# A fused two-layer cross-attention kernel: orders of their own for the preparation of the first batch and for the last batch

## The chip, the cores and the metric

The kernel runs on one NeuronCore of a Trainium2 chip. The metric is device time in microseconds (us) of one launch, the median of three runs. A profiled execution of the same program gives a trace of every instruction on the engines: TensorE (PE, with its weight loads as PEld), VectorE (DVE), ScalarE (ACT), GpSimd (POOL) and the queue of SyncE (SP), which issues the DMAs.

## What is computed

32 batches of 112 tokens with 320 channels attend, with 20 heads of 16, to 375 context rows of 512 channels, in two layers one after the other. Cut to what matters:

```python
def layer0(x, ctx, mask, ...):            # IP-adapter attention with a semantic term
    q = heads(x @ W_q); text, ip = ctx[:, :-4], ctx[:, -4:]
    p = softmax(q @ heads(text @ W_k).T * scale)
    text_out = p @ heads(text @ W_v)
    sem = l2norm(p @ text) @ l2norm(ip).T
    p_ip = softmax(q @ heads(ip @ W_k_ip).T * scale + 0.5 * sem) * mask
    return (text_out + p_ip @ heads(ip @ W_v_ip)) @ W_out + b + x

def layer1(x, ctx, ...):                  # four separate attentions, summed
    q = heads(x @ to_q_w)
    out = sum(softmax(q @ K_s.T * scale) @ V_s for s in ("txt", "obj", "oth", "ip"))
    return out @ to_out_w + b + x
```

The rows 0 to 77 (txt), 77 to 81 (obj), 81 to 85 (oth) and 85 to 375 (ip) have weights of their own in layer 1.

## The kernel before

**Steps.** The work of a batch is cut into named steps, written down in one hand-made list, `ORDER` (line 61). Each of TensorE, ScalarE, VectorE and GpSimd walks through the list in its own block and does its share of a step; SyncE follows its own sequence of loads and stores, some of which wait for a step. An engine works strictly in the order of its list, so the list sets what stands behind what on every engine. A step with a mark (`cT.0'`) belongs to the next batch: while a batch runs, the context of the next one is prepared.

**The three passes.** Before the loop, `AHEAD` (line 78) is the marked steps of `ORDER` alone: the preparation of batch 0. Then `ORDER` runs 31 times. At the end `LAST` (line 79) is the unmarked steps alone: batch 31, with no next batch to prepare. Both lists were cut out of `ORDER` by the mark.

**The steps that matter here.**
- `xT` transposes x, `q0` and `q1` are the query projections (six matmuls), `qAT`, `qBT` transpose the queries' two halves (high and low part, the low one with the negated maxima).
- `cT.0` to `cT.2` transpose the context in thirds. ScalarE copies `ctx_hi`, VectorE makes `ctx_lo` and frees the bank. `k0`, `v0` (layer 0), `k1`, `v1` (layer 1) are projections of a third of the context, twelve matmuls each; `k1.0txt`, `v1.0txt` are the text rows. `G` is the product of the context with itself, for the norm in the semantic term. `kT0`, `kT1` transpose the keys of a group of four heads.
- `nat0.n`, `nat1.n` compute the scores of head group n with the tokens on the partitions (line 703); VectorE takes their maxima (line 1075). `st0.n`, `st1.n` compute them with the keys on the partitions (line 716); ScalarE takes exponentials (`prob_hi` line 896, `prob` line 898; layer 1 only the latter). All of these share one set of score banks, so each waits for the reader of the one before.
- `quad0`, `pvz0` and `on0` (layer 0) and `pv1`, `on1` (layer 1) make the quadratic form, the values and the transposes of a group's output. `root`, `ipsc`, `sem`, `pipT`, `ipo` are the small softmax of layer 0; then come `attT0`, `out0`, and `xT1` leads to layer 1, `mix1`, `attT1`, `out1` to the store.

**Work banks.** Every step that writes a `work` tile takes one of three PSUM banks in turn, in the order of the list. The class `WorkBanks` counts, from the three lists, which bank a step gets, and how many signals of which engine say that the step three tiles earlier has been emptied (`free`, line 181). TensorE waits for that before it starts a step. Which engine frees a step's bank is in `FREED_BY`: for example VectorE for `cT`, `k0`, `q`, `kT0`, ScalarE for `xT`, `qAT`, `v0`.

**Waits beside the banks.** `v0.0`, `k0.0` and `G.0` wait until `cT.2` is emptied (line 589). `q0` waits for `xT0`, `qAT` for `qA`, a `nat` for the maxima of the group before, `qBT1.1` for all maxima, a `st` for the exponentials of the group before. Before the list, ScalarE and VectorE wait for stores of special rows to DRAM (lines 1160 to 1178).

Of the kernel before, what the change touches and what calls it, by code (L numbers as in the profile page):

```python
# [74 lines left out]
SPECIALS = ["ipT.0"] + [s for n in range(7) for s in (f"ipT.{n + 1}", f"ipk.{n}", f"ipv.{n}")]  # L75
SPECIALS += ["spT0", "ipT.8", "ipk.7", "ipv.7", "spk0", "spv0", "spT1", "ipT.9", "ipk.8", "ipv.8", "spk1", "spv1", "spT2", "ipT.10",
             "ipk.9", "ipv.9", "spk2", "spv2", "ipk.10", "ipv.10", "rnip"]
AHEAD = [s for s in ORDER if s.endswith("'")]
LAST = [s for s in ORDER if not s.endswith("'")]

FREED_BY = {"xT": "act", "q": "dve", "qAT": "act", "qBT": "act", "k1": "dve", "k0": "dve", "v1": "act", "v0": "act",
            "ipsc": "dve", "on0": "act", "on1": "dve", "kT0": "dve", "kT1": "dve", "pipT": "act", "ipo": "dve",
# [130 lines left out]
def cross_attention(nc, ins, out):  # L213
    with ExitStack() as ctx:
# [3 lines left out]
        def sem(name):  # L218
            return ctx.enter_context(nc.semaphore(name))
# [87 lines left out]
        work_full, freed_act, freed_dve = sem("work_full"), sem("freed_act"), sem("freed_dve")  # L307
        banks = WorkBanks(SPECIALS + AHEAD, ORDER, LAST, work_full, {"act": freed_act, "dve": freed_dve})
        special_in = [sem(f"special{s}_in") for s in range(len(SPECIAL))]
# [174 lines left out]
        def _(pool):  # L484
# [38 lines left out]
            def one_round(b, where, order):  # L523
                for step in order:
                    if parse(step)[0] not in CONTEXT:
                        attention(where, b.next() if step.endswith("'") else b, step)

            pool.wait_ge(small_in, 16 * N_SMALL)
            pool.wait_ge(masks_made, 1)
            one_round(Batch(-1), "first", AHEAD)  # L530
            pool.wait_ge(half_made, 1)
            pool.wait_ge(*banks.emptied("first", None, "rnip"))
            root(rnip[:], rnip[:]).then_inc(rnip_done, 1)
            for i in range(B - 1):
                one_round(Batch(i), "loop", ORDER)
            one_round(Batch(B - 1), "last", LAST)


        @block.tensor
        def _(pe):  # L540
# [238 lines left out]
            def one_round(b, where, order):  # L779
                for step in order:  # L780
                    of = b.next() if step.endswith("'") else b
                    (context if parse(step)[0] in CONTEXT else attention)(where, of, step)
# [5 lines left out]
            pe.wait_ge(w_lo_done, len(SPLIT_WEIGHTS))  # L788
            one_round(Batch(-1), "first", AHEAD)
            for i in range(B - 1):  # L790
                one_round(Batch(i), "loop", ORDER)
            one_round(Batch(B - 1), "last", LAST)


        @block.scalar
        def _(act):
# [122 lines left out]
            def one_round(b, where, order):  # L919
                for step in order:  # L920
                    of = b.next() if step.endswith("'") else b
                    (context if parse(step)[0] in CONTEXT else attention)(where, of, step)
# [15 lines left out]
            act.wait_ge(*banks.emptied("first", None, "rnip"))  # L938
            one_round(Batch(-1), "first", AHEAD)
            for i in range(B - 1):  # L940
                one_round(Batch(i), "loop", ORDER)
            one_round(Batch(B - 1), "last", LAST)


        @block.vector
        def _(dve):
            v = nc.vector

            def link(instruction):
                chain.link(dve, instruction)  # L950
# [200 lines left out]
            def one_round(b, where, order):  # L1151
                if where != "first":
                    chain.start(b)
                for step in order:
                    of = b.next() if step.endswith("'") else b
                    (context if parse(step)[0] in CONTEXT else attention)(where, of, step)
# [20 lines left out]
            link(v.memset(qB[:].bitcast(F32), 0.0))  # L1177
            one_round(Batch(-1), "first", AHEAD)
            for i in range(B - 1):
                one_round(Batch(i), "loop", ORDER)  # L1180
            one_round(Batch(B - 1), "last", LAST)

# [23 lines left out]
```

## Time and profile before

| | us |
|---|---|
| median of three runs | 2979.9 |
| the runs | 2976.08 to 2980.81 |
| profiled execution, its own time | 2979.52 |
| span of its trace | 2977.7 |
| TensorE busy | 2816.6 (95%) |
| VectorE busy | 1924.2 (65%) |
| ScalarE busy | 1425.2 (48%) |

The span runs from the first to the last instruction. The steady part, from 300 to 2880 us, has TensorE busy in 2502.59 of 2580.00 us; the rows further down look at the two ends. In the trace a time of a row is us from the start of the span. The granted clock of TensorE is given as a share of 2.4 GHz; 0.50 is 1.2 GHz.

### The profile page before, as it was taken

To read this page: it belongs to the slowest core of one execution; us is meant where nothing else is said; L and a number is where in the kernel's file an instruction comes from. 1 tells how busy PE (TensorE), PEld (TensorE's weight loads), DVE (VectorE), ACT (ScalarE), POOL (GpSimd) and SP (SyncE) were. 2 spreads that over 40 slices of the span, in tenths; PEclk is the share of its full clock that TensorE was granted. 3 is DMA by queue.
4 is the path that set the end of the run, shared out by engine and by line. 5 is a ranking of instruction groups with operands and counts; after the bars stand their busy time and mean duration, and the time that the engine had idled before them with its cause. 6 is when DMAs were issued, how large, how long until landed. Compare 5 with 4: busy or idle time off the path is not lost.

```text
span 2977.7 us, 83101 instructions
## 1 busy us (share of the span) xinstructions
PE 2816.6 (95%) x35288; PEld 2342.1 (79%) x35288; DVE 1924.2 (65%) x4320; ACT 1425.2 (48%) x3570; POOL 226.3 (8%) x173
## 2 busy tenths in 40 slices
PE   4899999999999999999999999999999999999997
PEld 3778888778888778888877788877888887788885
DVE  2266666667666666666666766666666666676664
ACT  2245454454554454545445455445454544545543
POOL 0200000000000000000000000000000000000000
PEclk8999999999999999999999999999999999999997
DMA  7200000000000000000000000000000000000000
GB/s 208 72 14 20 20 20 12 11 18 20 20 20 20 6 18 18 20 20 20 12 11 18 20 20 20 20 6 18 18 20 20 20 13 11 18 20 20 20 8 3
DMA packets 68455, 68.16 MB, mean 23 GB/s; under 512 B 31932, under 2 KB 51100, under 8 KB 68092
## 3 DMA queue, kind: packets, MB, share of 16 engines
q1 hardware_dynamic: 68092, 62.86, 7.2%
q8 instruction: 285, 4.67, 0.7%
q14 instruction: 78, 0.64, 0.1%
HBM read 51.86 MB, written 10.98 MB: 21 GB/s over the span
## 4 chain that ended last, share of the span: by engine, by line
PE 88%; DVE 5%; ACT 3%; DMA 2%; issue 1%; SPq 1%; DVEq 0%; ACTq 0%
PE work L544 51%; PE work L558 9%; PE scores L716 9%; PE heads_out L753 4%; PE heads_out L735 4%; PE scores L703 4%; PE heads_out L741 3%; DVE qB L1075 3%; PE heads_out L757 2%; PE work L767 2%; DMA ip_nat<-in_ctx 2%; ACT V L798 1%; DVE kB L1069 1%; ACT attT L798 1%; DVE part L1126 1%
## 5 line engine op out<-in xcount | busy, mean ns | idle before, releaser
L1075 DVE TENSOR_REDUCE qB<-scores 112x4 fp32r<-112x16 f32 (+3 forms) x800 | 577.2, 773 | 88.8 <-PE scores L703 88.8
L898 ACT ACTIVATE prob<-scores 125x448 f32<-125x448 f32 (+1 forms) x960 | 497.6, 555 | 36.2 <-PE scores L716 34.4
L1092 DVE TENSOR_TENSOR quad<-work,quad 125x448 f32<-125x448 f32 (+1 forms) x480 | 299.9, 625 | 190.6 <-PE work L544 163.4
L544 PE MATMUL work<-prob_hi,Gh 125*125 125x448 f32 (+1 forms) x960 | 373.5, 389 | 0.0
L544 PE MATMUL work<-prob_hi,Gl 125*125 125x448 f32 (+1 forms) x960 | 351.0, 366 | 0.0
L1087 DVE SCALAR_TENSOR_TENSOR quad<-prob,prob_hi 125x448 f32<-125x448 f32 (+1 forms) x480 | 296.3, 617 | 29.1 <-ACT prob L898 27.9
L896 ACT ACTIVATE prob_hi<-scores 125x448 fp32r<-125x448 f32 (+1 forms) x480 | 268.3, 559 | 94.1 <-PE scores L716 94.1
L499 POOL TENSOR_TENSOR t_f<-t_sq,minus_half 112x16 f32<-112x16 f32 x64 | 125.2, 1957 | 2331.2 <-DVE t_sq L1100 2331.2
L716 PE MATMUL scores<-qTA,kA 32*125 32x112 f32 (+1 forms) x3840 | 245.1, 284 | 1.6 <-ACT prob L898 1.6
L798 ACT ACTIVATE khl<-work 125x320 fp32r<-125x320 f32 (+1 forms) x192 | 83.9, 437 | 338.2 <-PE work L544 338.2
L716 PEld LDWEIGHTS scores<-qTA,kA 32*125 32x125 f32 (+1 forms) x3840 | 186.0, 184 | 60.1 <-issue 41.4
L716 PE MATMUL scores<-qTB,kB 32*125 32x112 f32 (+1 forms) x3840 | 229.8, 269 | 0.0
L798 ACT ACTIVATE oT<-heads_out 128x112 f32<-128x112 f32 (+1 forms) x320 | 117.2, 366 | 216.4 <-PE heads_out L741 146.7
L544 PEld LDWEIGHTS work<-prob_hi,Gh 125*125 125x125 f32 (+1 forms) x960 | 176.3, 184 | 36.3 <-issue 5.5
L798 ACT ACTIVATE kA<-work 128x375 fp32r<-128x375 f32 x320 | 152.6, 491 | 108.9 <-PE work L558 107.6
L544 PEld LDWEIGHTS work<-prob_hi,Gl 125*125 125x125 f32 (+1 forms) x960 | 177.4, 185 | 12.8
L716 PEld LDWEIGHTS scores<-qTB,kB 32*125 32x125 f32 (+1 forms) x3840 | 187.5, 185 | 0.0
L1018 DVE SCALAR_TENSOR_TENSOR kB<-work,is_hi,row_of 128x375 fp32r<-128x375 f32 x160 | 93.9, 605 | 126.4 <-ACT kA L798 126.4
L703 PE MATMUL scores<-kA,qTA 32*112 32x376 f32 x1280 | 138.8, 420 | 37.1 <-DVE qB L1075 26.8
L558 PE MATMUL work<-ident,khl 125*128 125x125 f32 x960 | 159.2, 280 | 3.5 <-DVE qB L988 0.7
L988 DVE SCALAR_TENSOR_TENSOR khl<-work,khl 125x320 fp32r<-125x320 f32 (+1 forms) x192 | 93.8, 488 | 95.2 <-ACT khl L798 95.2
L703 PEld LDWEIGHTS scores<-kA,qTA 32*112 32x112 f32 x1280 | 61.6, 169 | 110.2 <-issue 98.9
(213 smaller groups left out, 6364.6 us busy)
## 6 DMA issues: line engine op xcount, KB each, us to landing
ctx_nat<-in_ctx SPq DMA_DIRECT2D x32, 750.0 KB
x_nat<-in_x SPq DMA_DIRECT2D x32, 140.0 KB, 8.5
out<-y_out SPq DMA_DIRECT2D x32, 140.0 KB, 2.0
v_bd<-sp_v_dram SPq DMA_DIRECT2D x32, 100.0 KB
khl<-ip_k_dram SPq DMA_DIRECT2D x32, 100.0 KB
ip_k_dram<-ip_k SPq DMA_DIRECT2D x10, 300.0 KB, 3.2
ip_nat<-in_ctx SPq DMA_DIRECT2D x10, 240.0 KB
V<-ip_v_dram SPq DMA_DIRECT2D x32, 50.0 KB
```

Source lines behind the costliest of these rows:

```text
L499: return nc.gpsimd.tensor_tensor(dst, src, minus_half[:].to_broadcast(src.shape), ALU.pow)
L544: mm = nc.tensor.matmul(dst, lhsT, rhs, start=(n == 0), stop=(n == len(pairs) - 1))
L558: mm = nc.tensor.transpose(dst[0:cols, col:col + rows], src, ident[0:rows, 0:rows])
L703: mm = nc.tensor.matmul(scores[0:S, j, 0:TP], qT[layer][0][mine, n, :], kA[layer][mine, n, :], start=True, stop=True)
L716: mm = nc.tensor.matmul(scores[0:rows, j, c * S:(c + 1) * S], keys[layer][mine, n, c * TC:c * TC + rows], qT[layer][half][mine, n, :], sta ...
L735: nc.tensor.matmul(heads_out[j * HROWS:(j + 1) * HROWS, :], V0_flat[0:rows, c, value_columns(0, n * HG + j)], prob[0:rows, n % 2, c, j * S ...
L798: return nc.scalar.activation(dst, src, ACT.Copy, scale=scale)
L896: nc.scalar.activation(prob_hi[0:rows, buf, c, :].rearrange("p (h s) -> p h s", h=HG), src, ACT.Exp)\
L898: nc.scalar.activation(prob[0:rows, buf, c, :].rearrange("p (h s) -> p h s", h=HG), src, ACT.Exp)\
L1075: last = v.tensor_reduce(qB[:, n * HG:(n + 1) * HG, 1, s:s + 1], scores[0:S, 0:HG, t0:t1], AX_X, ALU.max, negate=True)
L1087: v.scalar_tensor_tensor(out=quad[0:rows, n % 2, part, :], in0=prob[0:rows, n % 2, part, :], scalar=2.0, in1=prob_hi[0:rows, n % 2, part, ...
L1092: v.tensor_tensor(quad[0:rows, n % 2, part, :], w[0:rows, 0:GW], quad[0:rows, n % 2, part, :], ALU.mult).then_inc(freed_dve, 1)
```

## The change

`AHEAD` and `LAST` are no longer cut out of `ORDER` but written out as lists of their own. Both hold the same steps as before, in another order. `ORDER`, every step's instructions and all sizes stay.

```diff
-AHEAD = [s for s in ORDER if s.endswith("'")]
-LAST = [s for s in ORDER if not s.endswith("'")]
+AHEAD = [
+    "xT0'", "cT.0'", "cT.1'", "q0'", "cT.2'", "v0.0'", "k0.0'", "k0.1'", "k0.2'", "v0.1'", "qAT0.0'", "kT0.0'", "kT0.1'",
+    "kT0.2'", "kT0.3'", "kT0.4'", "nat0.0'", "G.0'", "qAT0.1'", "k1.0txt'", "nat0.1'", "v0.2'", "nat0.2'", "G.1'", "nat0.3'",
+    "k1.1'", "nat0.4'", "qBT0.0'", "k1.2'", "qBT0.1'",
+]
+LAST = [
+    "st0.0", "ipsc", "quad0.0.0", "quad0.0.1", "st0.1", "quad0.0.2", "quad0.1.0", "quad0.1.1", "pvz0.0", "st0.2",
+    "quad0.1.2", "quad0.2.0", "quad0.2.1", "pvz0.1", "st0.3", "quad0.2.2", "quad0.3.0", "on0.1", "pvz0.2", "st0.4",
+    "quad0.3.1", "on0.2", "quad0.3.2", "quad0.4.0", "pvz0.3", "quad0.4.1", "on0.3", "root.0", "quad0.4.2", "pvz0.4", "on0.4",
+    "root.1", "v1.2", "sem", "v1.0txt", "kT1.0", "pipT", "ipo", "kT1.1", "kT1.2", "attT0", "out0", "xT1", "kT1.3", "q1",
+    "kT1.4", "qAT1.0", "qAT1.1", "nat1.0", "nat1.1", "nat1.2", "nat1.3", "nat1.4", "qBT1.0", "v1.1", "qBT1.1", "st1.0",
+    "st1.1", "pv1.0.0", "pv1.0.1", "st1.2", "on1.0", "pv1.1.0", "pv1.1.1", "st1.3", "on1.1", "pv1.2.0", "pv1.2.1", "st1.4",
+    "pv1.3.0", "pv1.3.1", "on1.2", "pv1.4.0", "pv1.4.1", "on1.3", "on1.4", "mix1", "attT1", "out1",
+]
```

Before, the two lists read, where they differ:

```
AHEAD  cT.0' cT.1' cT.2' v0.0' xT0' v0.1' k0.0' k0.1' k0.2' G.0' q0' kT0.0' kT0.1' kT0.2' kT0.3' kT0.4' qAT0.0' qAT0.1'
       nat0.0' nat0.1' v0.2' k1.0txt' nat0.2' G.1' nat0.3' k1.1' nat0.4' qBT0.0' k1.2' qBT0.1'
LAST   st0.0 v1.0txt quad0.0.0 ... pvz0.1 st0.3 on0.1 quad0.2.2 quad0.3.0 pvz0.2 ... on0.4 root.1 ipsc sem v1.1 kT1.0 v1.2
       pipT ipo kT1.1 attT0 out0 kT1.2 xT1 kT1.3 q1 qAT1.0 qAT1.1 nat1.0 kT1.4 nat1.1 nat1.2 nat1.3 nat1.4 qBT1.0 qBT1.1
       st1.0 ... st1.3 pv1.2.0 pv1.2.1 st1.4 on1.1 pv1.3.0 pv1.3.1 on1.2 on1.3 pv1.4.0 pv1.4.1 on1.4 mix1 attT1 out1
```

## Rows read from the trace of the kernel before

**Rows 1.** The page, busy us (share of the span) and instructions of each engine.
```profile
PE 2816.6 (95%) x35288; PEld 2342.1 (79%) x35288; DVE 1924.2 (65%) x4320; ACT 1425.2 (48%) x3570; POOL 226.3 (8%) x173
```

**Rows 2.** Windows: stretch, its length, each engine's busy us, granted clock, DMA.
```profile
121.50:128.00 6.50, 3.85 (x16) 3.80 (x16) 2.44 (x4) 0.25 (x1) 6.50 (x1) 0.50 0.07 17
...
145.50:152.00 6.50, 6.06 (x24) 5.61 (x25) 2.00 (x2) 0.44 (x1) 0.00 (x0) 0.50 0.09 9
...
2934.50:2949.00 14.50, 5.49 (x49) 3.38 (x49) 8.00 (x17) 2.22 (x5) 0.00 (x0) 0.50 0.00 0
2949.00:2964.50 15.50, 15.50 (x263) 13.08 (x263) 1.75 (x10) 7.01 (x15) 0.00 (x0) 0.50 0.01 2
```

**Rows 3.** Chain that ended last, preparation and first scores: start, us, what.
```profile
124.14 3.56 PE work L544 x12
...
128.27 10.84 PE work L544 x66
...
145.94 0.66 PE scores L703 x3
146.60 6.25 PE work L544 x24
...
162.53 0.79 PE scores L716 x24
```

**Rows 4.** Waits of TensorE, 116 to 163: total us, times, longest.
```profile
PE work L544 <- DVE ctx_lo L988: 7.3, 1, 7.3
PE scores L703 <- DVE qB L1075: 3.1, 2, 1.9
PE work L558 <- DVE qB L988: 0.7, 1, 0.7
PE scores L703 <- ACT qTA L798: 0.5, 1, 0.5
PE work L558 <- DVE kB L1018: 0.3, 1, 0.3
```

**Rows 5.** Timeline ahead of `v0.0`: start, us, engine, line, operation, idle before.
```profile
117.05 1.54 ACT L798 ACTIVATE ctx_hi<-work 128x500 fp32r<-128x500 f32 x3 [1.86 <-DMA ip_v_dram<-ip_v]
...
121.16 0.06 DVE L1175 MEMSET kA<- 128x5 f32 x1 [5.25 <-DMA sp_v_dram<-sp_v]
...
122.24 1.85 DVE L988 SCALAR_TENSOR_TENSOR ctx_lo<-work,ctx_hi 128x500 fp32r<-128x500 f32 x3
```

**Rows 6.** The same chain, an early group: transposes, ScalarE's copy, VectorE's half.
```profile
33.72 1.05 PE work L558 x4
34.79 0.58 ACT ip_hi L798
35.46 0.67 DVE ip_lo L988
```

**Rows 7.** Timeline of TensorE: the six matmuls of `q0`.
```profile
137.32 1.78 PE L544 MATMUL work<-w_q,xT 128*112 128x320 f32 x6
```

**Rows 8.** Chain that ended last, batch 31.
```profile
2893.30 0.79 PE scores L716 x23
...
2919.46 1.78 PE work L544 x12
...
2943.48 1.93 DVE qB L1075 x4
...
2945.90 1.47 PE scores L716 x20
...
2947.39 1.42 ACT prob L898 x3
...
2964.52 1.11 PE work L767 x6
```

**Rows 9.** Timeline of ScalarE, batch 31.
```profile
2892.78 0.46 ACT L798 ACTIVATE V1to<-work 77x320 f32<-77x320 f32 x1
...
2923.16 0.48 ACT L798 ACTIVATE kA<-work 128x375 fp32r<-128x375 f32 x1 [1.22 <-PE work L558]
```

## Prediction

> **What bounds the kernel now.** I read the page first. TensorE is busy for 95% of the span, the next engine for 65% [rows 1]; what is left to gain lies where TensorE waits or runs at half clock. The change touches two stretches: the preparation of batch 0, from the first context transposes to the first scores of batch 0 (`st0.0`), and batch 31. Everything between keeps its order and moves as a block.
>
> Second, the windows by stage [rows 2]. They show the granted clock at 1.2 GHz (0.50) in two pieces of the preparation and, in batch 31, all through the maxima and the score steps of layer 1, even where TensorE is busy in 15.50 of 15.50 us. At 1.2 GHz twelve matmuls of a projection take 3.56 us instead of 1.78, a score step 1.47 instead of 0.79 [rows 3, 8].
>
> Third, the chain of waits in the preparation [rows 3] and the waits of TensorE there [rows 4]. `v0.0` starts at 124.14 after 7.3 us of nothing, released by VectorE's last `ctx_lo`; VectorE had itself waited until 121.16 for the stores of the special rows, so its three copies begin only at 122.24 [rows 5]. Later TensorE waits 3.1 us for maxima and 1.5 us (0.7 + 0.5 + 0.3) around the key transposes. From `v0.0` to `st0.0` pass 162.53 - 124.14 = 38.39 us.
>
> Last, batch 31 from its chain [rows 8] and ScalarE's timeline [rows 9].
>
> **The preparation, part by part.** Nothing is added or removed; thirty steps change places.
>
> *xT0 and q0 come ahead.* `xT0` now goes first, `q0` before `cT.2`. Both fall into the 7.3 us in which TensorE had nothing; they cost nothing there. ScalarE's `xT` and `qA` copies fit in as well: its three `ctx_hi` run from 117.05 to 118.6 [rows 5], and then it has nothing until `v0.0` is done. Behind `v0.0` the two cost 128.27 - 124.14 - 3.56 = 0.6 [rows 3] and about 1.7 (`q0`'s six matmuls [rows 7]).
>
> *cT.2 comes behind them, and this has a price.* There are three work banks, given out in the order of the list. Before, `cT.2` was the third tile after `ipv.10` and ran at once. Now `xT0, cT.0, cT.1, q0, cT.2` follow each other, so `cT.2` takes the bank of `cT.0`, which VectorE frees with its first `ctx_lo`: 122.24 + 0.62 = 122.9. Only then come four transposes, ScalarE's `ctx_hi` and VectorE's `ctx_lo` in a row. The same three operations at 1.2 GHz stand in an early group: 33.72 to 35.46 + 0.67, that is 2.41 us with their gaps [rows 6]. With 0.1 for the two hand-overs `v0.0` starts at 125.4, 1.3 us later than now. (If the clock is still at 2.4 the transposes take half, and it is 0.8.) VectorE's two other `ctx_lo` and `qB` lie under this wait.
>
> *From `v0.0` to `st0.0`.* I take the 38.4 us apart. Waits: 3.1 + 1.5 = 4.6 [rows 4]. Half clock: 1.78 in `v0.0`, 0.3 in `xT0` and the start of `v0.1`, 0.2 in `nat0.1` (estimates from its 0.66), and 6.25 - 2 x 1.78 = 2.7 in `v0.2` with `k1.0txt` [rows 3, 8]; sum 5.0. That leaves 28.8 us of TensorE work at 2.4 GHz, and 26.7 without `xT0` and `q0`. Of the waits the new order keeps some. `G.0` and `k1.0txt` (2.1 + 1.8 us of work) now stand between `nat0.0` and `nat0.1`, so the first of the two waits for maxima, 1.9 us [rows 4], is hidden; with it goes the hole behind which the second piece at 1.2 GHz begins. `v0.1` and `qAT0.0` cover the k0.2 hand-over. Still late are the key transposes (bank reuse behind ScalarE and VectorE, about 1.0), `nat0.2` (VectorE first does `k1.0txt`'s half: 0.5), and `nat0.4` (1.1, unchanged: VectorE's `Gl` copies stand ahead of that maximum). 26.7 + 2.6 = 29.3 us at full clock.
>
> *The clock at `v0.0`.* It had fallen during the wait and was still down at 128.0, 3.9 us after the work began, and in the other piece at 152.0, 6.1 us after TensorE resumed at 145.94 [rows 2, 3]. Each us at 1.2 GHz loses about 0.47. I take 5.2 us, 2.4 lost; the ends are 1.9 and 3.0. `st0.0` then starts at 125.4 + 29.3 + 2.4 = 157.1 instead of 162.5: **5.4 us earlier**, with 4.8 to 5.9 from the clock and up to 6.4 if it is not down when `cT.2` runs. The queue of the loads is passed by nothing: its waits name the same steps, `kT0.4'` among them, and come earlier; the POOL order is the same apart from `xT0`, whose addition is done long before.
>
> **Batch 31, part by part.**
>
> *`ipsc` in place of `v1.0txt` behind `st0.0`.* About 1.0 us of work instead of 1.78. `st0.1` must wait for the last `prob`, which ScalarE ends at about 2892.8, when its next copy starts [rows 9]; TensorE's `st0.1` stands at 2893.30 because its own work lasted longer [rows 8]. With 0.14 for the hand-over it can stand at 2893.0: **-0.3**.
>
> *`v1.2`, `v1.0txt` behind the quadratic part, in place of `ipsc`, `v1.1`, `v1.2`.* Here a softmax runs on VectorE and ScalarE and ends in `pipT`. `v1.2` ends there at 2921.24 [rows 8], about when VectorE is done; the cover shrinks by 1.0 (`ipsc`, now earlier), but the small operations are what is late: 0. If the clock fell in this hole it would cost more (a rival).
>
> *`kT1.2` ahead of `attT0`.* ScalarE works in order, so `attT`'s copy waits for one more key copy of 0.48 us [rows 9], of which about 0.34 is hidden: **+0.1**. `kT1.3` stays behind `xT1`, `kT1.4` goes under `qA`'s copy: 0. The moves of `on0.1` and `on1.1` change only places among work that TensorE does anyway: 0.
>
> *`v1.1` between `qBT1.0` and `qBT1.1`.* `qBT1.1` waits for the last maximum, which starts at 2943.48 and lasts 1.93 [rows 8]; `nat1.4` ends as it starts, and the four transposes of `qBT1.0` take 1.05 at most [rows 6], so TensorE is free from about 2944.4 and 1.0 us are hidden. At 1.2 GHz `v1.1` takes 6.25 / 2 = 3.1 to 3.56 [rows 3]: `st1.0` begins 2.1 us later. At 2.4 GHz it would be 0.7.
>
> *What `v1.1` does to the clock.* Now TensorE runs in batch 31 at 1.2 GHz from 2934.5 at the latest to 2964.5, through all score steps [rows 2, 8]. `qBT1.0` and `v1.1` make 4.3 us of full-width work without a hole, and both times the clock came back in the preparation it did so inside or right behind projections, soon after 128.0 and 152.0. I take it that the clock is back when `st1.0` starts, that `st1.0` and `st1.1` run in 0.79 each (-0.7 twice), and that it is lost again in the 1.6 us in which TensorE waits for the exponentials between them (1.42 [rows 8] and two hand-overs): **-1.4**. Bounds: 0 and -7.1. The second is the layer at full clock to the end of `pv1.3`: a group then takes 0.79 + 1.42 for its exponentials + 0.2 of hand-overs = 2.4, four of them and a last 1.9 make 11.5, against 2964.5 - 2945.9 = 18.6 now [rows 8].
>
> A rule is weighed here. TensorE, busy in all of the 15.50 us, kept 0.50 [rows 2]: being busy did not raise the clock. The Trainium skill, page "TensorE: Matmul & The Clock Gate", section "Part 1: The HAM clock gate", says that "the default state is throttled, and activity releases the throttle"; by that alone `v1.1` would release it and the sum below holds or is beaten, while by the row filling TensorE does not suffice, and the first rival holds. This trace agrees with the rule in the projections and not in the score steps.
>
> *`on1.3` behind `pv1.4`.* `on1.2` and `on1.3` together took 1.11 us ahead of `pv1.4` [rows 8]; one of them now lies under `oT`'s copy: **-0.5**.
>
> Batch 31: -0.3 + 0.1 + 2.1 - 1.4 - 0.5 = 0.0.
>
> **Sum.** -5.4 + 0.0 against the profiled execution's own 2979.52 us (span 2977.7, 1.8 around it) gives 2974.1. The median of the three runs is 2979.9; 0.4 apart, so I don't scale.
>
> **The rivals.**
> 1. `v1.1` does not bring the clock back. For: the 15.50 us row. The -1.4 falls away: 2979.5 - 5.4 + 1.4 = 2975.5.
> 2. The clock comes back and stays. For: in the loop the same steps hold it. Against: in batch 31 nothing stands beside them. -5.4 - 0.3 + 0.1 + 2.1 - 7.1 - 0.4 = -11.0: 2968.5.
> 3. The hole before `pipT` lets the clock fall some 10 us earlier, over `out0` and `q1`, six matmuls and 1.7 us each [rows 7] that double: +3.4, 2977.5.
> 4. Slower than before: the clock does not return in the preparation. It is down when `v0.0` begins; in batch 31 it stayed down for 30 us [rows 2]. Each us costs 0.47; beyond 7.8 / 0.47 = 16.6 us at 1.2 GHz after `v0.0`, `st0.0` is later than now. If it came back only with `k1.1`, after about 24: 125.4 + 29.3 + 11.3 = 166.0, 3.5 late, 2983. Against: five projections stand in a row.
> 5. It does not do what it says, and a load that batch 0 waits for gives the gain back: no row shows such a wait; 2979.5.
>
> **How the numbers follow.** Forecast 0.42, rivals in order 0.27, 0.12, 0.09, 0.04, 0.06. The forecast's own range is 2972.5 to 2976. For 8 in 10 I go from 2970 to 2978: it takes in rival 1 and 3 and leaves out most of 2, 4 and 5. A measurement of this kernel tells about 0.2%, 6.0 us, from no change. Faster than that: all of rival 2 (0.12), some 4 in 10 of the forecast, whose centre stands 0.5 us short of that bound, and a little of rival 1: 0.36. Slower: rival 4 and a bad draw, 0.05. Within: 0.59.
>
> **What would show it.** In the trace after: `v0.0` near 125.4 (an earlier start proves the bank argument wrong); no wait of TensorE for `qB` of 1.9 us and no fall of the clock after `nat0.0`; `st0.0` near 157; in batch 31 `st0.1` 2.9 us after `st0.0`'s end, not 3.1; `v1.1` at 0.27 or 0.15 us a matmul; the granted clock in `st1.0`. I am wrong if `st0.0` comes later than 160, or if layer 1 of batch 31 runs at 2.4 GHz.

## The result, and the profile after

The changed kernel takes 2973.94 us in the median, the kernel before 2978.97 us over the runs that were made beside it. The ratio is 0.9984, with a 95% interval of 0.9977 to 0.9990: faster by 0.16%, clear of no change, and 0.2 us from the forecast 2974.1. One of the 22 executions of the changed kernel was a slow one of 8621.36 us and is left out of the ratio; without it the median is 2973.91. The parts of which the number is made did not come out so well: the preparation gave 1.0 us more than forecast, batch 31 lost 1.1 us instead of nothing, and inside batch 31 a loss that was 3.9 us worse than forecast and a gain that was 2.5 us better go against each other.

The line of the page that answers to [rows 1], of the kernel after:

```profile
PE 2815.1 (95%) x35288; PEld 2339.0 (79%) x35288; DVE 1922.3 (65%) x4320; ACT 1426.1 (48%) x3570; POOL 226.6 (8%) x173
```

The same number of instructions, and 1.5 us less of TensorE's busy time; most of the gain is time in which TensorE waited.

I cut each trace at six places that exist in every version: VectorE's copy of `rnip` (the last operation of the part that no version changes), `v0.0`, ScalarE's first exponential of batch 0, that of batch 31, and the first maximum and the first exponential of layer 1 in batch 31. Times in us, read off the timelines of the profiled executions:

| stretch | before | after |
|---|---|---|
| opening: start to `rnip` | 115.6 | 115.5 |
| `rnip` to `v0.0` | 8.5 | 9.9 |
| `v0.0` to the first exponential of batch 0 | 39.2 | 31.4 |
| from there to the first exponential of batch 31 | 2726.85 | 2726.65 |
| batch 31: to its first layer-1 maximum | 42.2 | 45.9 |
| to the first layer-1 exponential | 15.0 | 16.1 |
| to the end | 30.3 | 26.6 |

The preparation is 6.4 us shorter (47.75 to 41.36), batch 31 is 1.1 us longer (87.48 to 88.57).

The chain that ended last, kernel after, in the preparation (start, us, what); it answers to [rows 3, 5, 6]:

```profile
118.20 2.65 DMA sp_v_dram<-sp_v
...
122.15 0.69 DVE ctx_lo L1000
122.84 0.04 issue
122.89 1.11 PE work L570 x4
124.00 0.02 issue
124.02 0.60 ACT ctx_hi L810
...
124.71 0.69 DVE ctx_lo L1000
125.40 0.04 issue
125.44 10.39 PE work L556 x60
...
143.82 1.98 PE work L556 x12
...
156.04 0.79 PE scores L728 x24
```

What to see: after the stores of the special rows VectorE frees the bank with its first `ctx_lo`, and only then `cT.2`'s four transposes, the copy and the half follow one another; `v0.0` stands at 125.44 (forecast 125.4). Five projections follow without a hole, and `st0.0` comes at 156.04 instead of 162.53 in [rows 3]. `v0.2`, which shared 6.25 us with `k1.0txt`, is 1.98 here.

The waits of TensorE between 112 and 156, kernel after, against [rows 4]:

```profile
PE work L570 <- DVE ctx_lo L1000: 3.5, 1, 3.5
PE work L556 <- DVE ctx_lo L1000: 1.5, 1, 1.5
PE scores L715 <- DVE qB L1087: 1.2, 1, 1.2
PE work L556 <- ACT xT L810: 1.0, 1, 1.0
PE work L570 <- DVE kB L1030: 0.6, 1, 0.6
PE scores L715 <- ACT V L810: 0.5, 1, 0.5
```

The 1.9 us for a maximum are gone; the 1.2 ahead of `nat0.4` stay, as forecast. The first, second and fourth rows lie ahead of `v0.0`.

Windows of the kernel after (columns as in [rows 2]): the preparation, then batch 31.

```profile
122.00:125.40 3.40, 1.09 (x4) 0.71 (x4) 2.46 (x5) 0.59 (x1) 3.40 (x1) 0.50 0.11 30
125.50:128.00 2.50, 2.50 (x9) 2.50 (x10) 0.00 (x0) 0.00 (x0) 2.50 (x1) 0.50 0.00 0
128.50:156.00 27.50, 25.29 (x183) 22.45 (x181) 15.40 (x25) 7.96 (x22) 8.20 (x1) 1.00 0.04 8
...
2913.50:2917.00 3.50, 2.00 (x12) 1.36 (x12) 1.99 (x7) 1.47 (x6) 0.00 (x0) 1.00 0.00 0
2917.80:2927.00 9.20, 8.59 (x20) 4.94 (x21) 1.40 (x3) 1.05 (x4) 0.86 (x1) 0.50 0.01 2
...
2944.60:2947.00 2.40, 0.82 (x25) 0.69 (x24) 0.00 (x0) 1.97 (x5) 0.00 (x0) 1.00 0.00 0
2947.90:2954.00 6.10, 6.10 (x110) 5.18 (x107) 0.87 (x5) 3.28 (x7) 0.00 (x0) 0.50 0.01 3
2955.20:2961.00 5.80, 5.46 (x157) 4.36 (x153) 1.75 (x10) 3.84 (x9) 0.00 (x0) 1.00 0.03 6
```

The second piece at 1.2 GHz of the preparation is gone. In batch 31 there is a new one: around `pipT` TensorE works in 2.00 of 3.50 us, and behind that `out0` and `q1` run at 1.2 GHz. In exchange the clock is back for `st1.0`, is lost after it, and comes back shortly before 2955 (0.95 granted from 2954.5 to 2955.0), ten us behind `st1.0`, where before it took more than 18.6.

The hole itself, in TensorE's timeline of the kernel after:

```profile
2914.58 0.29 PE L570 MATMUL work<-ident,s_pip 112*80 112x112 f32 x1 [1.14 <-DVE s_pip L1134]
```

This is the longest pause in that stretch; before the change none of TensorE's pauses from 2912 to 2925 is over 0.6 us.

The chain of batch 31, kernel after, against [rows 8]:

```profile
2917.82 3.56 PE work L556 x6
...
2923.40 3.52 PE work L556 x6
...
2941.38 3.15 PE work L556 x12
...
2944.62 0.83 PE scores L728 x23
...
2947.03 0.91 PE scores L728 x24
...
2949.97 1.44 PE scores L728 x20
...
2954.26 0.95 PE scores L728 x21
2955.21 0.47 PE work L779 x3
...
2956.82 0.89 PE scores L728 x24
```

`out0`, `q1`, `v1.1`, then the score steps `st1.0` to `st1.4`: two near 0.8 to 0.9, one at 1.44, one at 0.95 with `on1.1` behind it, and the last at 0.89.

### The profile page after: what moved, and what is told of

Its sections match the earlier page's. It is cut to its first block, busy times and chain, and to the rows that moved or that the text cites. A ratio compares the mean times of both kernels' runs of the same rounds, so it can differ in the third digit from the quotient of the medians.

```text
span 2972.1 us, 83101 instructions
## 1 busy us (share of the span) xinstructions
PE 2815.1 (95%) x35288; PEld 2339.0 (79%) x35288; DVE 1922.3 (65%) x4320; ACT 1426.1 (48%) x3570; POOL 226.6 (8%) x173
## 4 chain that ended last, share of the span: by engine, by line
PE 86%; DVE 6%; ACT 3%; DMA 2%; issue 1%; SPq 0%; DVEq 0%; POOL 0%; ACTq 0%
PE work L556 50%; PE work L570 9%; PE scores L728 9%; DVE qB L1087 4%; PE heads_out L765 4%; PE scores L715 4%; PE heads_out L747 4%; PE heads_out L753 3%; PE heads_out L769 2%; PE work L779 2%; DMA ip_nat<-in_ctx 2%; ACT V L810 1%; DVE kB L1081 1%; ACT attT L810 1%; ACT kA L810 1%
```

## The experiments

Two theories were to be told apart. A: the gain is the preparation's, and batch 31 gives back what it wins. B: both ends share it. For the pieces a third question: whether the clock, fallen in thin stretches of TensorE's work, is what `out0`, `q1` and layer 1 pay for, or whether these steps are slow for another reason. A fill in what follows is a step `warm.n` on TensorE alone, n matmuls of 320 columns on weights, into a bank that is free at that time; nobody reads the result:

```diff
+                if stem == "warm":
+                    for k in range(n):
+                        nc.tensor.matmul(heads_bank[0:TC, 0:C], w_hi["k1ip"][:, k % EC, 0:TC],
+                                         w_hi["k1ip"][:, k % EC, :], start=True, stop=True)
```

Medians and ratios to the kernel before, run beside each. That kernel's own medians lay from 2978.55 to 2979.67 in these sets, so a difference of medians between two rows can be off by about 1 us; the ratios take that out, and their intervals reach 2 to 4 us to either side. The columns prep and last are the stretches from `rnip` to the first exponential of batch 0 and from that of batch 31 to the end, in the profiled execution:

| kernel | median us | ratio (95%) | prep | last |
|---|---|---|---|---|
| before | 2978.97 | | 47.75 | 87.48 |
| after | 2973.94 | 0.9984 (0.9977 to 0.9990) | 41.36 | 88.57 |
| preparation alone | 2974.29 | 0.9984 (0.9976 to 0.9993) | 41.57 | 87.45 |
| batch 31 alone | 2980.30 | 1.0006 (0.9997 to 1.0016) | 47.34 | 88.54 |
| `v1.1` early | 2971.54 | 0.9981 (0.9972 to 0.9990) | 41.09 | 85.03 |
| hole filled | 2971.50 | 0.9977 (0.9968 to 0.9986) | 41.49 | 84.96 |
| maxima filled | 2968.52 | 0.9966 (0.9954 to 0.9978) | 41.68 | 82.65 |
| preparation filled | 2972.89 | 0.9980 (0.9971 to 0.9988) | 39.65 | 87.42 |
| all filled | 2964.53 | 0.9952 (0.9940 to 0.9965) | 39.61 | 79.60 |
| `G.0` early | 2978.94 | 0.9998 (0.9989 to 1.0007) | 45.84 | 88.63 |
| `q0` behind | 2977.17 | 0.9995 (0.9986 to 1.0004) | 42.43 | 87.47 |
| exponential wait filled | 2973.09 | 0.9983 (0.9975 to 0.9992) | 40.90 | 86.34 |
| `q0` behind, again | 2976.86 | 0.9991 (0.9982 to 1.0000) | 42.83 | 88.84 |
| after, again | 2974.14 | 0.9984 (0.9975 to 0.9993) | 41.55 | 88.55 |

### The two halves alone

```diff
-LAST = [ "st0.0", "ipsc", ... ]
+LAST = [s for s in ORDER if not s.endswith("'")]
```

> Only the preparation has its new order; batch 31 runs in the old one. Theory A (the gain is made in the preparation, batch 31 gives none): the first scores of batch 0 start near 156 to 157 instead of 162.5, and the time is 5.4 to 6.5 us under before, the whole gain of the change or a little more (2972.5 to 2973.6 against 2979.0). Theory B (both ends share the gain): about half of it, 2976.5. If a later wait of batch 0 eats the lead, the time is that of before although the first scores start earlier.

The preparation alone has the ratio of the whole change, 0.9984; its preparation is 41.57, its batch 31 is that of before (87.45 and 87.48). No later wait eats the lead: the middle is 2726.78 here and 2726.85 before.

```diff
-AHEAD = [ "xT0'", "cT.0'", ... ]
+AHEAD = [s for s in ORDER if s.endswith("'")]
```

> Only batch 31 has its new order. Theory A: within 1.5 us of before, since what the new order wins at st0.1, at on1.3 and by the clock in st1.0 and st1.1 goes back in v1.1 (about 2 us) and, where the clock falls in the hole before pipT, in out0 and q1 (3.4 us at 1.2 GHz): from 2977.5 to 2980.5. Theory B: 2.5 us or more under before.

Batch 31 alone is not faster, its interval reaching from 0.9997 to 1.0016; in the trace it is 1.1 us longer. Other executions with this order of batch 31 and no fill in it lie between 87.42 and 88.84 in the table, so the loss is 0 to 1.4 us from one execution to the next. Theory A stands, B falls.

### The hole before pipT

Once real work is moved into it, once a fill:

```diff
-"v1.0txt", "kT1.0", "pipT", ... "qBT1.0", "v1.1", "qBT1.1"
+"v1.0txt", "kT1.0", "v1.1", "pipT", ... "qBT1.0", "qBT1.1"
```

> The changed kernel with v1.1 taken from between qBT1.0 and qBT1.1 and put behind kT1.0, into the hole before pipT. If v1.1 in its new place costs TensorE 2 us and opens the hole, and brings back less than that by the clock: out0 and q1 run at 2.4 GHz (1.9 each instead of 3.5), pipT starts up to 0.8 later, st1.0 no longer waits for v1.1, st1.0 and st1.1 run at 1.2 GHz; in all 2 to 4 us under the changed kernel, 2970 to 2972. If the place between the transposes is worth its price by the clock: the time of the changed kernel or more, 2974 to 2977.

```diff
-"v1.0txt", "kT1.0", "pipT"
+"v1.0txt", "kT1.0", "warm.6", "pipT"
```

> The changed kernel with six matmuls of 320 columns behind kT1.0, ahead of pipT, whose result nobody reads (0.9 us at 2.4 GHz, in a hole of 1.0). If the hole lets the clock fall and out0 and q1 pay for it: both at 1.9 instead of 3.5 us and 2 to 3.5 us under the changed kernel in the executions where the clock fell, 2971 to 2972 in the median. If the fall has another cause (the thin work from pipT to attT0), no change: 2974.

The chain of the kernel with the hole filled, at `out0` and `q1`:

```profile
2918.17 1.88 PE work L556 x6
...
2921.72 1.88 PE work L556 x6
```

Both run at 2.4 GHz, in 1.88 us each, and the stretch to the first maximum is 42.16 us again, as before the change. With `v1.1` early both take 1.88 as well; the stretch is 42.8, since `v1.1` makes `pipT` later, but its time is spared further down. Each is some 2.4 us under the changed kernel in the median (0.9 and 2.1 by the ratios), and 3.5 and 3.6 in the last stretch of the trace, as expected for a hole that costs the clock; the intervals of their ratios overlap with that of the changed kernel, so the medians alone would not settle it, the rows do. A second set of runs of the changed kernel was to show whether the low clock was an accident of one execution:

> The changed kernel once more, unchanged. If the fall of the clock in the hole before pipT belongs to the order: out0 and q1 of batch 31 near 3.5 us again and the stretch from the first exponential of batch 31 to its first layer-1 maximum near 45.9 us, not 42.2. If it was an accident of that execution: 1.9 each and 42.2. The preparation near 41.4 us from the copy of rnip to the first exponential in either case; the median near 2974.

Its chain of batch 31:

```profile
2919.26 3.55 PE work L556 x6
...
2924.83 3.52 PE work L556 x6
```

Among the profiled executions every one with this order of batch 31 and an unfilled hole lost its clock here: `out0` took 3.5 to 3.6 us in nine of nine, `q1` 3.2 to 3.5 in six and 1.88 in three. The stretch to the first maximum was 44.7 to 46.1 us, and 42.2 in the two with the old order.

### The waits of layer 1

```diff
-"nat1.0", "nat1.1", "nat1.2", "nat1.3", "nat1.4", ... "st1.0", "st1.1"
+"nat1.0", "warm.11", "nat1.1", "warm.11", "nat1.2", "warm.11", "nat1.3", "warm.11", "nat1.4", ... "st1.0", "warm.8", "st1.1"
```

> The changed kernel with eleven matmuls of 320 columns behind each of nat1.0 to nat1.3 of batch 31 and eight between st1.0 and st1.1, whose results nobody reads (1.6 and 1.2 us at 2.4 GHz, in waits of 2.1 and 1.6). The hole before pipT stays as it is. If TensorE's waits for the maxima and the exponentials are what holds layer 1 of batch 31 at 1.2 GHz: v1.1 in 1.8, every score step near 0.8 and every value step near 1.1, together 4 to 7 us under the changed kernel, 2967 to 2970. If these steps run at 1.2 GHz for what they are themselves, whatever stands beside them: st1.2 and later stay at 1.44 and the gain is under 2.5 us. If the waits are no free place: slower, since at 1.2 GHz eleven matmuls last 3 us.

The chain of this kernel, `v1.1` and `st1.2`:

```profile
2942.96 1.77 PE work L556 x12
...
2949.72 0.87 PE scores L731 x24
```

5.4 us under the changed kernel in the median, 5.9 in its last stretch: the score steps ran at 0.83 to 0.89 us throughout. So they do not run at 1.2 GHz for what they are themselves; with the waits ahead of and between them filled they keep 2.4. The part of the fill that lies between `st1.0` and `st1.1`, alone:

```diff
-"st1.0", "st1.1"
+"st1.0", "warm.8", "st1.1"
```

> The changed kernel with eight matmuls of 320 columns between st1.0 and st1.1 of batch 31 alone, whose results nobody reads (1.2 us at 2.4 GHz, in a wait of 1.6). If v1.1 has brought the clock back and this wait is what loses it again: all score steps behind it near 0.85, value steps near 1.1, 2.5 to 5 us under the changed kernel, 2969 to 2971.5. If the clock falls behind v1.1 for another reason, or had not come back: st1.2 at 1.44 as in the changed kernel and the time 2973.5 to 2975.

Windows of this kernel, `v1.1` and then `st1.0` to the end of the value steps:

```profile
2943.90:2946.80 2.90, 2.90 (x14) 2.71 (x14) 1.00 (x1) 0.54 (x1) 0.00 (x0) 0.60 0.00 0
2946.90:2960.50 13.60, 12.47 (x337) 10.37 (x337) 2.62 (x15) 9.16 (x21) 0.00 (x0) 1.00 0.01 4
```

The clock came back at the end of `v1.1` and stayed: the wait of 1.6 us is what loses it otherwise. The other traces say the same. In all nine executions with `v1.1` in this place and the maxima unfilled, `st1.0` behind it took 0.83 to 0.94 us, so `v1.1` brings the clock back each time; in the eight of them without this fill `st1.2` took 1.44, with it 0.87. The last stretch is 2.2 us shorter than that of the changed kernel. The median is less than 1 us lower, under what was expected and between the two forecasts; why it shows less than the trace stays open.

### The preparation

```diff
-"q0'", "cT.2'", "v0.0'"
+"q0'", "warm.20'", "cT.2'", "warm.8'", "v0.0'"
```

> The changed kernel with twenty matmuls of 320 columns between q0 and cT.2 of the preparation and eight between cT.2 and v0.0, whose results nobody reads (2.9 us in the wait of 3.5, 1.2 in that of 1.5). If the wait for the stores costs its clock as forecast: cT.2's transposes in 0.5 instead of 1.1, v0.0 near 124.9 instead of 125.4, v0.0 and k0.0 at 2.4 GHz, 1.5 to 2.5 us under the changed kernel, 2971.5 to 2972.5. If v0.0 is late for another reason than the clock: no change, 2974.

The chain of this kernel:

```profile
123.07 0.69 DVE ctx_lo L1003
...
123.81 0.66 PE work L570 x4
...
125.91 9.11 PE work L556 x60
```

Transposes in 0.66 instead of 1.11, `v0.0` 2.84 us behind VectorE's first `ctx_lo` instead of 3.29, and sixty matmuls in 9.11 instead of 10.39: the stretch is 1.7 us shorter. Only the last of the three is clearly the fill's. In two executions without it (`v1.1` early, exponential wait filled) the transposes took 0.66 and `v0.0` stood 2.84 and 2.85 behind too, so the clock at `cT.2` differs from one execution to the next; but the sixty matmuls took 10.56 and 10.37 there, 10.39 to 10.74 in the other executions with this order, and 9.11 and 9.12 in the two with the fill. Counted from the start of the span `v0.0` stands no earlier, because the opening of this execution was 0.9 us longer; the openings of the profiled executions lie between 115.4 and 120.1 us, almost as wide a spread as that of the runs of one kernel, 5.5 us.

All fills together:

> The changed kernel with the fills of the hole before pipT (six), of the maxima and exponentials of batch 31, and of the preparation, all together. If the three losses are separate, the gains add: 2.5 for the hole, 4 to 7 for the maxima, 1.5 to 2.5 for the preparation, 8 to 12 us under the changed kernel, 2962 to 2966. If the score steps hold the low clock by themselves: 2969 to 2971.

Windows of that kernel: the preparation, the softmax, the maxima, the scores and values of layer 1.

```profile
126.00:155.00 29.00, 26.79 (x189) 24.12 (x189) 15.41 (x25) 7.94 (x21) 11.64 (x1) 1.00 0.04 8
2908.00:2918.00 10.00, 8.35 (x58) 6.83 (x51) 5.37 (x16) 3.63 (x12) 2.87 (x3) 1.00 0.01 2
2924.00:2935.00 11.00, 9.47 (x65) 7.45 (x64) 7.96 (x17) 0.58 (x2) 0.00 (x0) 1.00 0.00 0
2937.50:2951.00 13.50, 12.38 (x337) 10.39 (x337) 2.63 (x15) 9.18 (x21) 0.00 (x0) 1.00 0.01 2
```

2964.53 us, 9.4 under the changed kernel; the separate gains (2.4, 5.4, 1.1) make 8.9. In the traces preparation and last stretch are together 10.7 us shorter, the single fills' shares 1.7, 3.6 and 5.9 make 11.2. So, as far as this can be told, the losses are separate and add. This version beats both kernels, by work whose result nobody reads.

```diff
-"v0.1'", "qAT0.0'", ... "G.0'", "qAT0.1'", "k1.0txt'", "nat0.1'", "v0.2'"
+"v0.1'", "G.0'", "qAT0.0'", ... "qAT0.1'", "nat0.1'", "k1.0txt'", "v0.2'"
```

> The changed kernel with G.0 put back ahead of the key transposes and k1.0txt back behind nat0.1, so that again nothing stands between the first two score steps of the preparation. If hiding the first maximum is a real part of the gain: TensorE waits near 1.9 us for it again, the clock falls there in most executions (v0.2 and k1.0txt at 1.2 GHz cost 2.7), and the time is 2 to 4.5 us over the changed kernel, 2976 to 2978.5. If the preparation's gain is that of xT0 and q0 under the wait alone: no change, 2974.

TensorE's waits for maxima in that kernel:

```profile
PE scores L715 <- DVE qB L1087: 3.9, 2, 2.7
```

The wait that the change had hidden is back with 2.7 us, `k1.0txt` and `v0.2` take 5.21 us together instead of about 3.7, and the preparation is 4.5 us longer; the median is 2978.94, 5.0 over the changed kernel (4.2 by the two ratios). Hiding this maximum is the larger part of the whole gain.

```diff
-"xT0'", "cT.0'", "cT.1'", "q0'", "cT.2'", "v0.0'"
+"xT0'", "cT.0'", "cT.1'", "cT.2'", "v0.0'", "q0'"
```

> The changed kernel with q0 put behind v0.0, so that cT.2 has again the bank of a tile that ScalarE frees early, and runs before the wait for the stores. If the bank is what makes v0.0 late: v0.0 starts 1.9 us after VectorE's first ctx_lo, as before the change, instead of 3.3, and q0 costs 1.7 behind it (more at 1.2 GHz): 0.3 to 1 us over the changed kernel, 2974.3 to 2975. If the bank is not the reason, v0.0 stays at 3.3 and the time is 1.7 us or more over the changed kernel.

> The kernel with q0 behind v0.0 once more, on the same chip as the changed kernel. In its first execution the trace showed the preparation 1.1 us longer than that of the changed kernel, but its time was 3.2 us over it, and the stretch ahead of the preparation, which is the same in all these kernels, was 2.6 us longer. If that opening varies from execution to execution: the trace shows another opening, the preparation again 1 to 1.5 us longer, and the median is 1 to 2 us over the changed kernel of the same chip. If q0 behind v0.0 costs more than its preparation shows: the opening is again near 118 us and the median again 3 us over.

The wait of TensorE ahead of `v0.0`, in the first of the two:

```profile
PE work L556 <- DVE ctx_lo L1000: 5.9, 1, 5.9
```

`v0.0` starts 8.53 us behind `rnip` in both, as before the change, and 1.9 behind VectorE's first `ctx_lo`: the bank is the reason for the 1.4 us. (Here `cT.2` has the bank of `xT0`. Before the change it had that of `rnip`, the tile three places ahead, which VectorE empties by 115.9; the prediction's "third tile after `ipv.10`" is one tile short, which changes nothing here.) The preparation is 1.1 and 1.3 to 1.5 us longer than that of the changed kernel, as expected. The medians are 3.2 and, on the same chip as the changed kernel's second set, 2.7 us over it, more than the 0.3 to 1 and 1 to 2 that were expected. Both profiled executions had the longest openings of all, 118.1 and 120.1 us. Whether this order has something to do with that, though nothing ahead of `rnip` is changed, or whether it is chance, stays open.

## Why the prediction was right, and where it was wrong

*The bank of `cT.2`: right.* 1.3 us later were forecast, 1.4 measured, and with `q0` behind they are gone.

*From `v0.0` to `st0.0`: right in its mechanism, the term too long by 1.1.* 31.7 us were forecast (29.3 at full clock and 2.4 for the clock), 156.04 - 125.44 = 30.6 came out. The remaining waits are 0.6 + 0.5 + 1.2 = 2.3 instead of 2.6, and the work at full clock is then 27.0 instead of 26.7. The clock cost less: the sixty matmuls took 10.39 us where 9.11 is what they take at 2.4 GHz, 1.3 lost instead of 2.4. It was back between 128.0 and 128.5, where I had put 5.2 us behind the start of `v0.0`, from pieces of 3.9 and 6.1. Total of the preparation: 6.4 instead of 5.4. So the fourth rival, a clock that stays down here, did not come.

*`st0.1`: right.* 2886.40 - 2883.51 = 2.89 us behind `st0.0` in the chain after, 0.24 less than before.

*The hole before `pipT`, costed at 0: wrong.* This is the step that failed. I had named what hides the edit, small operations that are late anyway, and that holds: `pipT` itself was not late. But the cover was also what held TensorE's clock, and the rival that said so had 0.09. Filled, the stretch to the first maximum is 3.7 us shorter. This is the third rival, come true beside a total that still hit. The row that could have told it is [rows 4] beside [rows 2]: in the preparation, too, the clock fell in a stretch of short waits between transposes and score steps, none of them over 2 us.

*`v1.1` and the clock: the return and the loss right, the second return missed.* `v1.1` took 3.15 and brought the clock back, `st1.0` and `st1.1` ran in 0.83 and 0.91, and the wait between them lost it, so the first rival falls. `st1.0` began 1.7 us later, counted from the start of the last maximum, where 2.1 were forecast. What the sum did not have is a second return: the clock was back shortly before 2955, some nine us earlier than before, counted from `st1.0`. From the first layer-1 exponential to the end the forecast had -0.7 for `st1.1` and -0.5 for `on1.3`, and -3.7 came. From there on layer 1 did run at 2.4 GHz, which had been named as a sign of being wrong. The rule that was weighed (the Trainium skill, page "TensorE: Matmul & The Clock Gate", section "Part 1: The HAM clock gate", activity releases the throttle) agrees with the window from 2944.6, granted 1.00 behind `v1.1`, and not with that from 2947.9, 0.50 with TensorE busy in 6.10 of 6.10 us.

Why the clock came back earlier the second time stays open. The new place of `on1.1` is not the reason: it runs at 2955.21, when the clock was already back. Nor is it the first return: with `v1.1` early `st1.0` and `st1.1` ran in 1.47 and 1.51, at 1.2 GHz, and the clock still came back in `st1.3`, 11 us behind `st1.0`. The fourth score step of that kernel, and of the preparation alone with the old order of batch 31:

```profile
2951.65 1.00 PE scores L728 x20
...
2951.57 1.44 PE scores L720 x20
```

*The sum.* -6.4 and +1.1 in the trace, -5.3 together, against -5.4 and 0.0: 0.1 us apart; the opening and the middle give another 0.3. That the total hit is luck in part: in batch 31 a loss of 3.7 that was costed at 0 met an unforeseen gain of 2.5, and the 1.1 left over met the 1.0 that the preparation gave beyond its forecast.

## What to carry to other kernels

When work is taken out of a stretch because a chain of small operations sets its end there, ask what that work did for TensorE's clock: a hole of 1.1 us among thin steps cost 1.7 to 3.4 us in the two products behind it. Put the moved work where a wait stands that nothing else fills (here the first maximum, 4.5 us with the clock), and follow the banks: a tile that moves three places inherits another engine's release. At the two ends of a pipelined loop, where nothing overlaps, 86 spare matmuls in waits gave 7 us more than the best order here.

## What was not expected of the hardware

The score and value steps of layer 1, small matmuls four at a time, kept a granted clock of 0.50 through 15.50 us without a pause before the change, and of 1.00 through 13.50 us with fills ahead of them: the same steps run at either level, and filling the waits ahead of and between them was enough to keep the higher one. And the opening, the same instructions in all versions, lasted from 115.4 to 120.1 us, a spread almost as large as the change.
